# Block attention with routing: normalised rows made by ScalarE instead of VectorE, and VectorE's, ScalarE's and TensorE's lists put in another order

## The chip, the cores and the metric

The kernel runs on one core of one Trainium2 chip. The metric is the time of one execution of the whole program in device microseconds. Three runs of the kernel before took 3877.24, 3883.87 and 3887.21 us; the median is 3883.87 us.

## The reference: what is computed

The program is a network of four layers on 4096 rows of 128 numbers. The change lies in one stage of it, the attention of the first layer, which the kernel runs together with the routing of the mixture of experts that follows it. In the reference, cut to these:

```
x = x + attn(layernorm(x))          # first: blocks of 64 rows, 8 heads of 16
    q, k, v = src @ Wq + bq, src @ Wk + bk, src @ Wv + bv
    probs = softmax(q k^T / 4)      # within each block of 64 rows
    out = (probs @ v) @ Wo + bo
x = x + 0.5 * moe(layernorm(x))     # then: 64 experts, 8 for each row
    gates = softmax(x @ wg.T)
    w, idx = top_k(gates, 8);  w = w / max(sum(w), eps)
    ...                             # rank within each expert, capacity 160
layernorm(x) = (x - mean) / sqrt(var + 1e-5)
```

So each row is normalised twice in this stage: once as input of the attention, and once, after the attention's result has been added to it, as input of the routing and the experts.

## The kernel before, in words

The stage is `block_attention` (L2476). It holds a `BlockAttention` (L2035) and, as its member `r`, a `Routing` (L1755). Each engine runs its own list, written out by hand in the methods `pool`, `sp`, `dve`, `act` and `pe`; they meet through semaphores alone. The attention treats 16 blocks of 256 rows (two tiles of 128), the routing 8 groups of 512 rows (four tiles). Every list runs over the same 31 steps, b = -5 to 25 (`steps`, L2104), and in one step works on different blocks: `real(b + 6)` is the block whose rows are normalised, b + 5 the one whose rows are transposed, b + 4 the one whose queries, keys and values are made, b + 2 the one whose scores and maxima are taken, b the one whose probabilities are made and weighed, b - 1 the one that is finished and added to the state. A routing group is started once its two blocks are finished: `group(b, 3)` is the group whose rows are made and transposed in step b (odd steps from b = 3), `group(b, 4)` the one whose logits and gates are made, `group(b, 5)` the one whose eight experts are chosen, `group(b, 6)` the one whose slots are numbered and whose rows are sent (even steps from b = 6). After step 16 the shared expert runs as well (`shared`, L2114).

VectorE's list (`dve`, L2202) in a step: maxima of the scores (L2169), the routing's rows (L1872), slots (L1919 to L1936), centre (the logits less their maximum, L1881), divide (L2176, L2180), values (L2190), the attention's rows (`dve_rows`, L2161), gates (L1886), choose (L1893 to L1905), weights (L1912 to L1916), finish (the residual sum, L2199), the routing's statistics (L1857) and, in even steps, root (an inverse square root by twelve small operations, L143 to L148 and L174 to L178). The attention's own statistics and roots are made ahead of the loop (`Norms`, L235).

ScalarE's list (`act`, L2294): queries and keys (L2261), probabilities (L2276), the turned result (L2292), the routing's turned rows (`act_front`, L1962), the exponentials of the gates (L1966), the turned maxima (L2268), the turned rows of the attention (L2254), the sums (L2284).

TensorE's list (`pe`, L2434): scores (L2342), queries and keys (L2322), turn (L2381), rank (L2001), logits (L1994), probabilities (L2342), values (L2322), front (the transposes of the routing's rows, L1983), back (L2399), rows (the transposes of the attention's rows, L2331), maxima (L2392), weigh (L2421), out (L2322). An instruction that waits holds up all that stand behind it. Banks are shared: rows of block b + 5 (L2331) wait until VectorE has taken the values of b + 4 out of the same bank; weigh waits until ScalarE has taken front (L1962), VectorE the logits (L1882) and the ranks (L1926) out of the banks that it writes.

GpSimd (`pool`, L2118) adds the output's bias to the state (`pool_residual`, L2101, once the block's rows have been made from it) and sends a group's rows to the experts' table (`pool_send`, L1819): 32 indirect transfers of 128 rows each (L1815). The first three groups are always sent; the others only if an expert still has room, which here holds for one more. SyncE moves queries, keys and maxima between places in memory.

## Time and profile before

| | us |
|---|---|
| median of three runs (lowest, highest) | 3883.87 (3877.24, 3887.21) |
| the profiled execution's own time | 3874.83 |
| span of its profile | 3873.1 |
| busy in the span: TensorE, VectorE, ScalarE, GpSimd | 2752.7, 2056.0, 1398.8, 1888.6 |
| TensorE's mean granted clock, as a share of full speed | 0.813 |
| the stage: first row operation to the end of its shared part | 665.8 to about 1105 |

The profiled execution lies a little under the three timed runs. A row of a timeline gives the start in us from the start of the span, how long it lasted, the engine, the line of the kernel, the operation, what it writes and reads, and how many like it were run together; in square brackets how long the engine had been idle before it and what ended that. PE is TensorE, DVE is VectorE, ACT is ScalarE, POOL is GpSimd.

### The profile page before, as it was taken

The numbers are of one execution on the slowest core, as the hardware profiler recorded it, in microseconds if no ns is written. First come the engines' busy times: TensorE is split into PE (matmuls) and PEld (weight loads), VectorE is DVE, ScalarE is ACT, GpSimd is POOL, SyncE is SP. The second block draws the span as 40 slices with busy tenths as digits, with TensorE's granted clock in tenths as the row PEclk, the third lists the DMA queues.
The fourth block names the chain that finished last, engine by engine and source line by source line (L and its number), as shares of the span: only waits on it lengthen the run. The fifth ranks groups of instructions, "written<-read, shape, count | busy, mean of one in ns | idle before, by whom it ended". The sixth has DMA issues, their size and how long they took to land. (4 is left out here: it accounts for less than half of the span.)

```text
span 3873.1 us, 69226 instructions
## 1 busy us (share of the span) xinstructions
PE 2752.7 (71%) x24495; PEld 1757.3 (45%) x24514; DVE 2056.0 (53%) x6059; ACT 1398.8 (36%) x2956; POOL 1888.6 (49%) x2272
## 2 busy tenths in 40 slices
PE   1223894734689755889998998854588886998763
PEld 1112784422478623455555555444233333554352
DVE  4337334423523264548863776312699998776313
ACT  1111121301212131426653465323667662654323
POOL 5550675254138730229982122355588885133354
PEclk7666997756699977869988898677799997998587
DMA  9000796111049854201000111122111120110123
GB/s 360 32 1 0 180 225 156 44 59 27 26 104 230 194 199 130 118 15 18 18 8 10 20 23 26 35 63 81 65 73 77 55 88 12 20 26 24 34 74 89
DMA packets 222614, 294.17 MB, mean 76 GB/s; under 512 B 36592, under 2 KB 179471, under 8 KB 216176
## 3 DMA queue, kind: packets, MB, share of 16 engines
q1 hardware_dynamic: 168432, 245.65, 20.4%
q0 software_dynamic: 47616, 39.44, 5.3%
q10 hardware_dynamic: 6272, 5.24, 0.6%
q8 instruction: 174, 2.85, 0.3%
q14 instruction: 120, 0.98, 0.1%
HBM read 181.88 MB, written 107.12 MB: 75 GB/s over the span
## 5 line engine op out<-in xcount | busy, mean ns | idle before, releaser
L3673 POOL TENSOR_TENSOR l3am_db<-l3am_du,l3am_bs 128x512 f32<-128x512 f32 x256 | 318.1, 1270 | 45.5 <-DVE l3am_hh L3894 44.7
L4013 PE MATMUL l3am_y<-l3am_hc,ident 128*128 128x512 f32 x512 | 284.5, 640 | 78.4 <-DVE l3am_hc L3902 77.2
L1161 POOL TENSOR_TENSOR l2a_pT<-l2a_pT,kept 128x512 int32<-128x512 int32 x224 | 278.9, 1280 | 68.4 <-ACT l2a_pT L1368 68.4
L3894 DVE TENSOR_TENSOR_SCAN l3am_hh<-l3am_dA,l3am_db 128x512 f32<-128x512 f32 x256 | 300.1, 1209 | 21.3 <-ACT l3am_dA L3803 11.9
L2985 POOL DMA_INDIRECT l0f_table<-l0f1e_y,l0f1e_idx x128 | 179.5, 1402 | 176.9 <-DVE l0f1e_idx L2957 128.3
L2985 POOL DMA_INDIRECT l0f_table<-l0f2e_y,l0f2e_idx x128 | 178.8, 1397 | 177.5 <-DVE l0f2e_idx L2957 133.1
L1249 DVE CUSTOM_DVE_ANT_0 l2a_junk<-l2a_s,addend 128x256 f32<-128x256 f32 x512 | 188.4, 421 | 64.2 <-PE l2a_s L1485 59.0
L1815 POOL DMA_INDIRECT l0f_rows<-l0f1r_row,l0f1r_idx x160 | 157.2, 982 | 112.3 <-issue 77.6
L1242 DVE TENSOR_REDUCE l3f2a_mx<-l3f2a_s 128x2 f32<-128x512 f32 x256 | 166.2, 685 | 53.9 <-PE l3f2a_s L1485 51.8
L1368 ACT ACTIVATE l3f2a_pT<-l3f2a_e 128x512 f32<-128x512 f32 x256 | 141.8, 596 | 145.1 <-PE l3f2a_e L1502 101.2
L1368 ACT ACTIVATE l3f1a_pT<-l3f1a_e 128x512 f32<-128x512 f32 x256 | 141.4, 596 | 139.2 <-PE l3f1a_e L1502 99.1
L1242 DVE TENSOR_REDUCE l3f1a_mx<-l3f1a_s 128x2 f32<-128x512 f32 x256 | 165.5, 685 | 48.8 <-PE l3f1a_s L1485 46.6
L4013 PEld LDWEIGHTS l3am_y<-l3am_hc,ident 128*128 128x128 f32 x512 | 95.7, 200 | 204.8 <-DVE l3am_hc L3902 143.7
L3803 ACT ACTIVATE l3am_dA<-l3am_dl,l3am_al 128x512 f32<-128x512 f32 x256 | 167.2, 682 | 58.5 <-POOL l3am_dl L3662 29.7
L1502 PE MATMUL l2a_e<-l2a_qk 32*128 32x256 f32 x1024 | 180.5, 434 | 10.9 <-DVE l2a_pT L1169 10.9
L1502 PE MATMUL l3f2a_e<-l3f2a_qk 32*128 32x256 f32 x1024 | 182.5, 451 | 2.5 <-issue 2.0
L1485 PE MATMUL l3f2a_s<-l3f2a_qk 32*128 32x256 f32 x1024 | 181.0, 453 | 3.7 <-issue 3.7
L1502 PE MATMUL l3f1a_e<-l3f1a_qk 32*128 32x256 f32 x1024 | 178.5, 440 | 3.0 <-issue 2.3
L1485 PE MATMUL l3f1a_s<-l3f1a_qk 32*128 32x256 f32 x1024 | 175.7, 439 | 2.2 <-issue 1.9
L1485 PE MATMUL l2a_s<-l2a_qk 32*128 32x256 f32 x1024 | 170.4, 445 | 0.0
L3902 DVE TENSOR_TENSOR l3am_hc<-l3am_hh,l3am_c 128x512 f32<-128x512 f32 x256 | 161.4, 672 | 2.7 <-DMA l3f1a_wg<-in_L_ffn_gate_w 1.6
L1815 POOL DMA_INDIRECT l0f_rows<-l0a_row,l0a_idx x128 | 124.6, 974 | 69.4 <-issue 61.1
(807 smaller groups left out, 7002.1 us busy)
## 6 DMA issues: line engine op xcount, KB each, us to landing
l3am_bs<-l3a_b SPq DMA_DIRECT2D x32, 1024.0 KB, 6.7
l0f1m_w<-in_L_ffn_expert_w SPq DMA_DIRECT2D x64, 384.0 KB
l0f2m_w<-in_L_ffn_expert_w SPq DMA_DIRECT2D x64, 384.0 KB
l0f_rows<-blank SPq DMA_DIRECT2D x8, 1930.0 KB, 15.4
l0f1m_w<-in_L_ffn_expert_w SPq DMA_DIRECT2D x64, 192.0 KB
l0f2m_w<-in_L_ffn_expert_w SPq DMA_DIRECT2D x64, 192.0 KB
l1a_top<-l1a_kernel SPq DMA_DIRECT2D x12, 1024.0 KB, 11.9
l3f_rows<-blank SPq DMA_DIRECT2D x8, 1440.0 KB, 12.0
```

Of the source, the lines that this page charges most:

```text
L1161: self.nc.gpsimd.tensor_tensor(t, t, self.kept[:, f // 8 % 2, :].unsqueeze(1).to_broadcast([P, 2, 2 * P]), ALU.mult).then_inc(self.cut_g, 1)
L1242: self.nc.vector.tensor_reduce(self.mx[n % 3][:, t, col:col + 2], self.sb_[f % 3][:, :].rearrange("p (h s) -> p h s", h=2), AX_X, ALU.max) ...
L1249: m = self.nc.vector.tensor_tensor_reduce(out=self.junk[:, 2 * (f % 2) + q, :], in0=self.sb_[f % 3][:, 2 * P * q:2 * P * q + 2 * P], in1=s ...
L1368: self.nc.scalar.activation(self.pT[f % self.NP][:, :], self.eb[f % 3][:, :], ACT.Exp).then_inc(self.p_ready, 1)
L1485: m = self.nc.tensor.matmul(self.sb_[f % 3][:, 2 * P * q:2 * P * q + 2 * P], self.qk[n % 4][rows, s, 0, t * P:(t + 1) * P], self.qk[n % 4] ...
L1502: m = self.nc.tensor.matmul(self.eb[f % 3][:, 2 * P * q:2 * P * q + 2 * P], self.qk[b % 4][rows, s, 1, kh * P:(kh + 1) * P], self.qk[b % 4 ...
L1815: g.indirect_dma_start(out=self.m.rows, out_offset=bass.IndirectOffsetOnAxis(ap=self.idx[u][:, t, j:j + 1], axis=0), in_=self.row[u][:, t, ...
L2985: g.indirect_dma_start(out=tables[p], out_offset=bass.IndirectOffsetOnAxis(ap=idx[u % RING][:, a:a + 1], axis=0), in_=y[u % RING][:, a, :] ...
L3673: G.tensor_tensor(db[j][n % 2][:, :], du[j][k % 2][:, :], bs[s // QUARTER][:, s % QUARTER, :], ALU.mult).then_inc(db_ready[j], 1)
L3803: A.activation(dA[j][n % 2][:, :], dl[j][k % 2][:, :], ACT.Exp, scale=al[:, j, s:s + 1]).then_inc(dA_ready, 1)
L3894: V.tensor_tensor_scan(hh[j][n % 2][:, :], dA[j][n % 2][:, :], db[j][n % 2][:, :], 0.0, ALU.mult, ALU.add).then_inc(h_ready, 1)
L4013: T.matmul(yb[j][:, :], c.ident[:, :], hc[j][n % 2][:, :], start=(s == 0), stop=(s == N - 1)).then_inc(summed, 1)
```

## The change

The rows of both norms are made by ScalarE, as `x * y + shift` with the inverse root `y` as a scale for each row and a shift of `-mean * y`. VectorE makes the shifts: 8 for the routing (`Routing.dve_shift`), two for the attention (`BlockAttention.dve_shift`). `act_normal` makes the attention's two tiles and `Routing.act_rows` the routing's four. The lists become:

- VectorE: maxima, divide, statistics (of the block before: b - 2), root and shift (in the odd step of the group's rows, no longer at the end of the even step ahead of it), values, centre, weights (one step later than before), slots, gates, choose, finish.
- ScalarE: the routing's rows and their turned copy go behind the attention's (turned maxima, turned rows, own rows), ahead of the sums. The first block's rows are made ahead of the fills of `act_setup`.
- TensorE: front goes behind back, rows and maxima, right ahead of weigh.

Some waits are added so that a buffer is not written while it is read. `Routing.dve_rows` stays, for another stage.

```diff
--- before.py
+++ after.py
@@ -1786,6 +1786,7 @@
         self.gT = [ph.sb(f"gT{i}", [P, self.F, GT]) for i in range(2)]
         self.st, self.mv = ph.sb("rst", [P, 2, 6]), ph.sb("rmv", [P, TILES, 2])
         self.rsqrt = Rsqrt(ph, c, "rln", TPG)
+        self.shift, self.shifted = ph.sb("rshift", [P, TPG]), ph.sem("rshifted")
         (self.shared_in, self.consts, self.stats, self.moments, self.rows_ready, self.fronted, self.xT_ready,
          self.l_done, self.l_ready, self.e_ready, self.steps, self.masked, self.before_ready, self.ranked, self.rank_read, self.idx_ready,
          self.least_ready, self.full_ready) = (
@@ -1861,6 +1862,8 @@
 
     def dve_root(self, v, n):
         v.wait_ge(self.moments, TPG * (n + 1))
+        if n:
+            v.wait_ge(self.rows_ready, TPG * n)
         self.rsqrt.dve(v, self.mv[:, TPG * n:TPG * (n + 1), 1], n, 1.0, LN_EPS)
         self.rsqrt.dve_newton(v, n)
 
@@ -1871,6 +1874,22 @@
         for t in range(TPG):
             self.nc.vector.tensor_scalar(self.row[u][:, t, 0:D], self.c.x[:, a + t, :], self.mv[:, a + t, 0:1],
                                          self.rsqrt.y[:, t:t + 1], ALU.subtract, ALU.mult).then_inc(self.rows_ready, 1)
+
+    def dve_shift(self, v, n):
+
+        if n:
+            v.wait_ge(self.rows_ready, TPG * n)
+        v.wait_ge(self.rsqrt.solved, n + 1)
+        self.nc.vector.scalar_tensor_tensor(out=self.shift[:, :], in0=self.mv[:, TPG * n:TPG * (n + 1), 0], scalar=-1.0,
+                                            in1=self.rsqrt.y[:, :], op0=ALU.mult, op1=ALU.mult).then_inc(self.shifted, 1)
+
+    def act_rows(self, a, n):
+        u = n % self.DEPTH
+        a.wait_ge(self.shifted, n + 1)
+        a.wait_ge(self.rows_free, n + 1)
+        for t in range(TPG):
+            self.nc.scalar.activation(self.row[u][:, t, 0:D], self.c.x[:, TPG * n + t, :], ACT.Identity,
+                                      bias=self.shift[:, t:t + 1], scale=self.rsqrt.y[:, t:t + 1]).then_inc(self.rows_ready, 1)
 
     def spread(self, a):
         return a.unsqueeze(2).to_broadcast([P, TPG, self.E])
@@ -1909,6 +1928,7 @@
 
     def dve_weights(self, v, n):
         V, u, E = self.nc.vector, n % self.DEPTH, self.E
+        v.wait_ge(self.rows_free, n + 1)
         self.step(v, V.tensor_reduce(self.total[:, :], self.top[:, :, :], AX_X, ALU.add))
         self.step(v, V.tensor_scalar(self.total[:, :], self.total[:, :], 2.0 ** -23, None, ALU.max))
         self.step(v, V.reciprocal(self.total[:, :], self.total[:, :]))
@@ -2066,6 +2086,7 @@
          self.qkT_ready, self.v_done, self.v_ready) = (
             ph.sem(s) for s in ("made", "rows", "xb_ready", "turned", "xnT_ready", "qk_done",
                                 "qkT_ready", "v_done", "v_ready"))
+        self.shift, self.shifted = ph.sb("shift", [P, TILES]), ph.sem("shifted")
         self.first_made = ph.sem("first_made")
         self.qk_in = [ph.sem(f"qk_in{i}") for i in range(2)]
         self.mx_in = [ph.sem(f"mx_in{i}") for i in range(2)]
@@ -2153,13 +2174,12 @@
 
 
 
-    def dve_rows(self, v, n):
-        self.norms.wait(v, 2 * n + 1)
-        if n >= 2:
-            v.wait_ge(self.turned, n - 1)
-        for t in range(2 * n, 2 * n + 2):
-            self.nc.vector.tensor_scalar(self.xn[n % 2][:, t % 2, :], self.c.x[:, t, :], self.norms.mv[:, t, 0:1],
-                                         self.norms.y[:, t:t + 1], ALU.subtract, ALU.mult).then_inc(self.rows, 1)
+    def dve_shift(self, v, part):
+
+        self.norms.wait(v, (self.norms.head, TILES)[part] - 1)
+        a, b = ((0, self.norms.head), (self.norms.head, TILES))[part]
+        self.nc.vector.scalar_tensor_tensor(out=self.shift[:, a:b], in0=self.norms.mv[:, a:b, 0], scalar=-1.0,
+                                            in1=self.norms.y[:, a:b], op0=ALU.mult, op1=ALU.mult).then_inc(self.shifted, 1)
 
     def dve_maxima(self, v, n):
         v.wait_ge(self.s_done, n + 1)
@@ -2202,36 +2222,36 @@
     def dve(self, v):
         r = self.r
         self.norms.dve(v, 0)
-        self.dve_rows(v, 0)
+        self.dve_shift(v, 0)
         self.norms.dve(v, 1)
         r.dve_start(v)
         for b in self.steps():
             to_row, to_gate, to_choose, to_slot = (self.group(b, n) for n in (3, 4, 5, 6))
             if self.real(b + 2):
                 self.dve_maxima(v, b + 2)
+            if self.real(b - 1):
+                self.dve_divide(v, b - 1)
+            if self.real(b - 2):
+                v.wait_ge(self.finished, b - 1)
+                r.dve_stats(v, b - 2)
             if to_row is not None:
-                r.dve_rows(v, to_row)
-            if to_slot is not None:
-                r.dve_slots(v, to_slot)
+                r.dve_root(v, to_row)
+                r.dve_shift(v, to_row)
+            if self.real(b + 4):
+                self.dve_values(v, b + 4)
+            if b == -3:
+                self.dve_shift(v, 1)
             if to_gate is not None:
                 r.dve_centre(v, to_gate)
-            if self.real(b - 1):
-                self.dve_divide(v, b - 1)
-            if self.real(b + 4):
-                self.dve_values(v, b + 4)
-            if self.real(b + 6):
-                self.dve_rows(v, b + 6)
+            if to_slot is not None:
+                r.dve_weights(v, to_slot)
+                r.dve_slots(v, to_slot)
             if to_gate is not None:
                 r.dve_gates(v, to_gate)
             if to_choose is not None:
                 r.dve_choose(v, to_choose)
-                r.dve_weights(v, to_choose)
             if self.real(b - 1):
                 self.dve_finish(v, b - 1)
-                v.wait_ge(self.finished, b)
-                r.dve_stats(v, b - 1)
-            if self.group(b, 2) is not None:
-                r.dve_root(v, self.group(b, 2))
             if self.shared(b) is not None:
                 r.dve_shared(v, self.shared(b))
         r.dve_add(v, GROUPS - 1)
@@ -2246,6 +2266,14 @@
                      ).then_inc(self.first_made, 1)
         A.activation(self.qk[0][:, :, 1, :], c.nil[:, 0:4 * P].rearrange("p (s n) -> p s n", s=2), ACT.Copy, bias=1.0
                      ).then_inc(self.first_made, 1)
+
+    def act_normal(self, a, n):
+        a.wait_ge(self.shifted, self.norms.part(2 * n) + 1)
+        if n >= 2:
+            a.wait_ge(self.turned, n - 1)
+        for t in range(2 * n, 2 * n + 2):
+            self.nc.scalar.activation(self.xn[n % 2][:, t % 2, :], self.c.x[:, t, :], ACT.Identity,
+                                      bias=self.shift[:, t:t + 1], scale=self.norms.y[:, t:t + 1]).then_inc(self.rows, 1)
 
     def act_rows(self, a, n):
         a.wait_ge(self.turned, n + 1)
@@ -2293,6 +2321,8 @@
 
     def act(self, a, ready):
         r = self.r
+        self.act_normal(a, 0)
+        self.act_setup()
         for b in self.steps():
             if b == -4:
                 ready()
@@ -2302,14 +2332,17 @@
                 self.act_probs(a, b)
             if self.real(b - 1):
                 self.act_back(a, b - 1)
-            if self.group(b, 3) is not None:
-                r.act_front(a, self.group(b, 3))
             if self.group(b, 4) is not None:
                 r.act_exp(a, self.group(b, 4))
             if self.real(b + 2):
                 self.act_maxima(a, b + 2)
             if self.real(b + 5):
                 self.act_rows(a, b + 5)
+            if self.real(b + 6):
+                self.act_normal(a, b + 6)
+            if self.group(b, 3) is not None:
+                r.act_rows(a, self.group(b, 3))
+                r.act_front(a, self.group(b, 3))
             if self.real(b):
                 self.act_sums(a, b)
             if self.shared(b) is not None:
@@ -2452,14 +2485,14 @@
                 self.pe_probs(pe, b)
             if self.real(b + 4):
                 self.pe_values(pe, b + 4)
-            if self.group(b, 3) is not None:
-                r.pe_front(pe, self.group(b, 3))
             if self.real(b - 1):
                 self.pe_back(pe, b - 1)
             if self.real(b + 5):
                 self.pe_rows(pe, b + 5)
             if self.real(b + 2):
                 self.pe_maxima(pe, b + 2)
+            if self.group(b, 3) is not None:
+                r.pe_front(pe, self.group(b, 3))
             if self.real(b):
                 self.pe_weigh(pe, b)
             if self.real(b - 1):
@@ -2517,7 +2550,6 @@
                 a.wait_ge(weights, 64)
                 a.wait_ge(ready, 1)
 
-            at.act_setup()
             at.act(a, queries)
 
         @block.tensor
```

## Rows read from the trace of the kernel before

**Rows 1.** Timeline of VectorE, start and duration in us: maxima of b = 2, 3, 4, statistics
```profile
713.28 1.39 DVE L2169 TENSOR_REDUCE l0a_mx<-l0a_strip 128x4 f32<-128x256 f32 x4
...
720.42 0.49 DVE L1857 BATCH_NORM_STATS2 l0a_rst<-x_state 128x6 f32<-128x128 f32 x2
...
723.48 1.42 DVE L2169 TENSOR_REDUCE l0a_mx<-l0a_strip 128x4 f32<-128x256 f32 x4
...
731.07 1.39 DVE L2169 TENSOR_REDUCE l0a_mx<-l0a_strip 128x4 f32<-128x256 f32 x4
```
**Rows 2.** Timeline of GpSimd: the first of 32 transfers of each send
```profile
757.72 1.08 POOL L1815 DMA_INDIRECT l0f_rows<-l0a_row,l0a_idx  x1 [0.16 <-issue]
...
821.25 0.99 POOL L1815 DMA_INDIRECT l0f_rows<-l0a_row,l0a_idx  x1 [0.15 <-issue]
...
883.39 0.99 POOL L1815 DMA_INDIRECT l0f_rows<-l0a_row,l0a_idx  x1 [8.27 <-DVE l0a_idx L1933]
...
946.97 0.97 POOL L1815 DMA_INDIRECT l0f_rows<-l0a_row,l0a_idx  x1 [22.98 <-issue]
```
**Rows 3.** Timeline of TensorE: its first matmuls after a send, and the bursts
```profile
758.29 0.42 PE L2421 MATMUL l0a_acc<-l0a_pT,l0a_va 64*32 64x64 f32 x3 [0.32 <-issue]
...
803.03 0.75 PE L2342 MATMUL l0a_strip<-l0a_qk 32*64 32x64 f32 x25 [1.14 <-issue]
...
928.84 1.25 PE L2342 MATMUL l0a_strip<-l0a_qk 32*64 32x64 f32 x58 [0.44 <-issue]
...
992.12 1.01 PE L2342 MATMUL l0a_strip<-l0a_qk 32*64 32x64 f32 x40 [0.45 <-issue]
```
**Rows 4.** Groups of the stage by line: the two kinds of rows
```profile
L2161 DVE TENSOR_SCALAR l0a_xn<-x_state,carried_mv,carried_y 128x128 f32<-128x128 f32 x32 | 9.5, 341 | 3.8 <-PEq L47 3.8
L1872 DVE TENSOR_SCALAR l0a_row<-x_state,l0a_rmv,l0a_rln_y 128x128 f32<-128x128 f32 x32 | 8.9, 342 | 0.1
```
**Rows 5.** Timeline of ScalarE in another stage: rows made with a column's scale and shift
```profile
2730.83 1.63 ACT L3721 ACTIVATE l3am_xn<-x_state,l3am_shift,l3am_ln_y 128x128 f32<-128x128 f32 x4
```
**Rows 6.** Timeline of VectorE: weights to finish of b = 5; maxima to values, b = 10
```profile
748.96 0.18 DVE L1912 TENSOR_REDUCE l0a_total<-l0a_top 128x4 f32<-128x32 f32 x1
...
750.00 0.42 DVE L2199 TENSOR_TENSOR x_state<-l0a_back,x_state 128x256 f32<-128x256 f32 x1
...
879.08 1.38 DVE L2169 TENSOR_REDUCE l0a_mx<-l0a_strip 128x4 f32<-128x256 f32 x4
...
882.42 0.18 DVE L1933 TENSOR_SCALAR l0a_idx<-l0a_last 128x32 uint32<-128x32 f32 x1
882.51 0.42 DVE L1881 TENSOR_REDUCE l0a_rmx<-l0a_acc 128x4 f32<-128x256 f32 x1
...
883.31 0.25 DVE L2176 RECIPROCAL l0a_rz<-l0a_back 128x16 f32<-128x16 f32 x1
...
883.93 0.41 DVE L2190 TENSOR_TENSOR l0a_va<-l0a_front,l0a_bv 128x256 f32<-128x256 f32 x1
```
**Rows 7.** Timeline of all engines: values to turned rows; front, its copy, scores; values
```profile
716.36 0.42 DVE L2190 TENSOR_TENSOR l0a_va<-l0a_front,l0a_bv 128x256 f32<-128x256 f32 x1 [1.07 <-PE l0a_front L2322]
...
718.08 0.36 ACT L2254 ACTIVATE l0a_xnT<-l0a_front 128x256 f32<-128x256 f32 x1
...
726.50 0.66 PE L1983 MATMUL l0a_acc<-ident,l0a_row 128*128 128x128 f32 x4
...
727.69 0.59 ACT L1962 ACTIVATE l0a_xT<-l0a_acc 128x512 f32<-128x512 f32 x1
...
729.79 0.92 PE L2342 MATMUL l0a_strip<-l0a_qk 32*64 32x64 f32 x64
...
734.71 0.42 DVE L2190 TENSOR_TENSOR l0a_va<-l0a_front,l0a_bv 128x256 f32<-128x256 f32 x1
```
**Rows 8.** Timeline after the fourth send: front of b = 13, its finish
```profile
998.55 1.11 PE L1983 MATMUL l0a_acc<-ident,l0a_row 128*128 128x128 f32 x4
...
1003.43 0.42 DVE L2199 TENSOR_TENSOR x_state<-l0a_back,x_state 128x256 f32<-128x256 f32 x1 [0.88 <-PE l0a_back L2322]
```

## The prediction

> **What bounds the kernel now.** I read the windows of the block-attention stage first (660 to 1105 us of the span), then the timeline of each engine in it, then the rows of single operations. The profiled execution took 3874.83 us (span 3873.1 us), 9 us under the median of 3883.87 us; I add the difference worked out in it to the median. All the changed code runs in this stage, and what follows it starts when the stage ends.
>
> The reader is to see two regimes. In the first, from the first maxima to 757 us, one step of the loop (one block of 256 tokens) takes 7.6 us (b = 3, 723.48 to 731.07) to 10.2 us (b = 2, 713.28 to 723.48) [rows 1]. b = 2 is the longer because VectorE does statistics and root there, 3.06 us between 720.42 and 723.48, ahead of the maxima that TensorE waits for [rows 1]. In the second, GpSimd sends a group's 32 scatters, four times, from 757.72, 821.25, 883.39 and 946.97 us [rows 2]. Then TensorE gets its instructions slowly: three matmuls at 758.29, single ones later, until a burst at 803.03; for the third send the burst is at 928.84 [rows 3]. That is 45.3 and 45.45 us after the first descriptor, whatever else is ready. The four sends are 63.5, 62.1 and 63.6 us apart: 45.3 us of starvation and some 18 us in which the rest of a step and part of the next are done. What the change is worth must be read in those 18 us, in the steps before the first send, and in the tail.
>
> **Removed from VectorE.** 32 row operations of the routing (8.9 us) and 32 of the attention (9.5 us), for ten small ones of some 0.18 us [rows 4]. That would be worth 18.4 - 1.8 = 16.6 us only if VectorE's work alone set the pace. I credit nothing for it by itself: I follow the chain instead.
>
> **Added to ScalarE.** The same operation, 128x128 with scale and bias from a column, stands in another stage: four take 1.63 us [rows 5], so two some 0.87. TensorE's transposes of the attention's rows are a step behind their making, so those two are hidden as far as TensorE goes; the routing's four are not. GpSimd's residual, and so its send, waits for the two as well, but in the step of a send the indices come later. At the stage's start 0.3 us more for the first rows, and the fills now behind them, are covered by the weights, which TensorE waits for anyway. No queue of transfers is moved. Of the new waits, VectorE's root waits for the rows of the group before (two steps old) and weights for a free row buffer (eight for eight groups): neither holds anything. ScalarE's four rows wait for the shift, and behind them in its list stand front's copy, which weigh waits for, and the sums, which the next turn waits for.
>
> **The odd step (b = 3, 5, ... with a routing group's rows).** Root and shift now stand ahead of the values, and the routing's rows at the end of ScalarE's list, so the parts line up. From the start of the maxima: maxima 1.4 and divide 0.62 (883.31 to 883.93) to 2.0 [rows 6]; statistics and root 3.06 to 5.05; shift to 5.3; values at 5.3. From values to the end of ScalarE's copy of the turned rows passes 2.08 us (716.36 to 718.44) [rows 7]: 7.35. The attention's two rows, overlapping a little, to 8.15, the routing's four to 9.7. TensorE's front follows, and in program order stands before weigh, out and the next scores, since weigh writes the bank that front used. From front to the next maxima b = 3 took 4.57 us (726.50 to 731.07); 0.5 of that was ScalarE being late with the copy (it starts at 727.69, front ends at 727.16), and 0.15 VectorE being late after the scores ended at 730.71 [rows 7, 1]. That leaves 3.9: the next maxima come at 13.65. Before, b = 3 took 7.6 us.
>
> **The even step.** Values can start 3.9 us in (734.71 less 731.07, plus what the statistics no longer take from the maxima's start and the ranks) [rows 7, 1]. Then centre 0.8 (882.51 to 883.31), weights 1.04 (748.96 to 750.00), and slots, 2.1 (from 879.08 to the indices' end at 882.60, less the maxima) [rows 6]: indices at 8.2; the third send began 0.8 after them (883.39), so the send starts 9.0 into the step. Without slots, at b = 4, weigh waits for centre (5.0) and the step is some 7.8 us by the same 2.4 from weigh to the next maxima.
>
> **The sum.** To the first send, from the maxima of b = 2 at 713.28: b = 2 without statistics and root 7.6 (they began at 720.42, and the next scores end some 0.5 later), then 13.65, 7.8, 13.65, 9.0, together 51.7 us against 44.4 (757.72): **+7.3**. At a send TensorE is now past weigh and out and into the scores, so it starves further on. How far it gets in the shadow is not shown by any row; the most there could be is the whole odd step, the least the scores alone. At the first burst 25 of the 64 scores were left, at the third 58 [rows 3]: with 16 of out and, as an estimate, 20 of weigh it did some 75 matmuls in one shadow and 42 in the other. Scores, queries and keys, and the turn need some 84 and the next probabilities 64; I take it that about 40 of the 84 are done before it slows, and that the burst finds it at the end of the probabilities, the value nearest to those counts. Root and shift are then done in the shadow, as root is today. From the burst to the next maxima: values 0.65, then the 8.35 us of the odd step from values on, and 2.4 because TensorE's groups are slower after a shadow (front 1.11 against 0.66) [rows 8, 7]: 11.5. Period 45.35 + 11.5 + 9.0 = 65.85, against 63.5, 62.1 and 63.6: **+8.3**. (In the third the missing rows of blocks past 15 save about what the fourth send's check costs.) After the fourth send, from the burst to the residual sum took 11.3 us (992.12 to 1003.43) [rows 3, 8]; now 8.6, as weigh and out of the step before are done: -2.7. In the four steps from there to the front of the last group, b = 15 becomes 1.9 us longer (turn and divide, some 1.3, now ahead of statistics and root; ScalarE's four rows 0.5 longer than VectorE's), b = 17 0.7, and the two even steps 0.3 and 0.6, with weights (1.04) ahead of slots and partly under cover: estimates by the same chain, +3.5. Behind it TensorE is busy without a gap in the shared part, unchanged. Sum +7.3 + 8.3 - 2.7 + 3.5 = **+16.4 us**: 3891 us on the profiled execution, 3900 us on the median.
>
> **The rivals.** Everything hangs on where TensorE stands at the burst.
> (a) Faster: instructions come a whole stretch ahead, so that TensorE slows only after the odd step's front. Root, ScalarE's rows and front are then all hidden, and the burst needs just weigh, out, scores, 3.6 us, in place of 11.5: 3 x 7.9 and some 6 in the tail less, 16.4 - 29.7 = -13.3: 3871 us. Against it: TensorE slowed at 758.29, 0.6 us after the first descriptor of 757.72 [rows 2, 3]; a long stretch in hand would have carried it further. It decides if the shadow holds 100 matmuls more than I take.
> By the Trainium skill, Runtime: NRT & Kernel Launch, section Instruction fetch mechanics, a sequencer fetches the next block of 256 instructions while it executes the current one, mostly hidden; by that this rival would hold, and the time would be its 3871 us. The slow matmuls of this trace disagree.
> (b) Faster: VectorE's total sets every step, and 16.6 us go: 3867 us. For it: the indices, centre, divide and values of b = 10 follow one another without a gap, 882.42 to 883.93 [rows 6]. Against: front and weigh stand behind ScalarE's list, whatever VectorE has left.
> (c) About the same: the burst finds TensorE 3 us further along, behind rows and maxima: -12, so +4.4: 3888 us.
> (d) Slower still: only the scores are done in the shadow, and the odd step runs whole and slow, 15.7 in place of 11.5: 3 x 4.2 and 4 in the tail more, +33: 3917 us.
> That the change does not do what it says (no load of another function table, say) I see no ground for: this stage's copies and biased copies stand side by side with no load between them.
>
> **How the numbers follow.** My forecast 0.47, (d) 0.15, (c) 0.26, (a) 0.08, (b) 0.04. What a measurement can tell from no change is 0.3%, 11.7 us: 3872.2 to 3895.5 us. Slower: 0.47 + 0.15 = 0.62; same: 0.26; faster: 0.12. The range leaves out (a), (b) and the upper half of (d): 3873 to 3915 us; the forecast's own, 3894 to 3906 us.
>
> **What would show it.** Right: the timeline of an unstarved odd step has values some 5.3 us behind the start of the maxima, ScalarE's four rows behind its two, front of TensorE waiting for them, and 13 to 14 us from maxima to maxima; even steps near 8 us without slots; first send near 765 us; sends some 66 us apart; bursts still 45 us after a send. Wrong: odd steps under 11 us, sends under 63 us apart (TensorE found far along at the burst), or a shadow that is not 45 us long.

## Result and the profile after

The changed kernel took 3904.57 us (median of 10 runs, 3897.07 to 3911.32) against 3879.51 us (10 runs, 3874.83 to 3888.21) for the kernel before: a ratio of 1.0062, 95% interval 1.0050 to 1.0074, some 25 us slower. The prediction was 3900 us, worked out as +16.4 us. By the time itself it is 4.6 us off, by the change 8.7: the kernel before measured 4.4 us lower in the ten runs than in the three from which the prediction started, so part of the nearness is luck. The profiled execution of the changed kernel has a span of 3897.2 us, 24.1 us more than that of before.

The stage runs from its first transposes to its last residual sum. These are its two ends in the timeline of the kernel before:

```profile
666.48 0.69 PE L2331 MATMUL l0a_front<-ident,l0a_xn 128*128 128x128 f32 x2 [36.77 <-DVE l0a_xn L2161]
...
1103.55 0.69 DVE L1949 SCALAR_TENSOR_TENSOR x_state<-l0a_back,x_state 128x512 f32<-128x512 f32 x1 [3.04 <-PE l0a_back L2024]
```

And this is the timeline of the changed kernel, rows of several engines in order of time (its lines lie up to 33 further down in the file):

```profile
662.64 0.69 PE L2364 MATMUL l0a_front<-ident,l0a_xn 128*128 128x128 f32 x2 [37.86 <-ACT l0a_xn L2275]
...
708.64 1.42 DVE L2189 TENSOR_REDUCE l0a_mx<-l0a_strip 128x4 f32<-128x256 f32 x4 [0.39 <-PE l0a_strip L2375]
...
716.04 1.42 DVE L2189 TENSOR_REDUCE l0a_mx<-l0a_strip 128x4 f32<-128x256 f32 x4 [0.39 <-PE l0a_strip L2375]
...
721.43 0.16 DVE L1883 SCALAR_TENSOR_TENSOR l0a_rshift<-l0a_rmv,l0a_rln_y 128x4 f32<-128x4 f32 x1
721.51 0.42 DVE L2210 TENSOR_TENSOR l0a_va<-l0a_front,l0a_bv 128x256 f32<-128x256 f32 x1
...
723.49 0.36 ACT L2282 ACTIVATE l0a_xnT<-l0a_front 128x256 f32<-128x256 f32 x1
...
723.75 0.86 ACT L2275 ACTIVATE l0a_xn<-x_state,l0a_shift,carried_y 128x128 f32<-128x128 f32 x2
724.52 1.63 ACT L1891 ACTIVATE l0a_row<-x_state,l0a_rshift,l0a_rln_y 128x128 f32<-128x128 f32 x4
...
726.20 1.12 PE L2003 MATMUL l0a_acc<-ident,l0a_row 128*128 128x128 f32 x4 [3.03 <-ACT l0a_row L1891]
...
731.54 1.42 DVE L2189 TENSOR_REDUCE l0a_mx<-l0a_strip 128x4 f32<-128x256 f32 x4 [0.77 <-PE l0a_strip L2375]
...
764.65 1.08 POOL L1816 DMA_INDIRECT l0f_rows<-l0a_row,l0a_idx  x1 [1.15 <-issue]
...
773.83 1.12 PE L2414 MATMUL l0a_back<-ident,l0a_oU 128*128 128x128 f32 x4
...
801.59 0.47 ACT L2289 ACTIVATE l0a_qkT<-l0a_front,l0a_bqs 128x256 f32<-128x256 f32 x1 [37.13 <-issue]
...
809.54 0.26 DVE L2196 RECIPROCAL l0a_rz<-l0a_back 128x16 f32<-128x16 f32 x1 [29.05 <-remote]
...
810.24 0.80 PE L2375 MATMUL l0a_strip<-l0a_qk 32*64 32x64 f32 x32 [0.35 <-issue]
...
810.97 1.08 PE L2355 MATMUL l0a_front<-l0a_wv,l0a_xnT 128*32 128x128 f32 x16
...
813.51 0.42 DVE L2210 TENSOR_TENSOR l0a_va<-l0a_front,l0a_bv 128x256 f32<-128x256 f32 x1
...
823.54 1.42 DVE L2189 TENSOR_REDUCE l0a_mx<-l0a_strip 128x4 f32<-128x256 f32 x4 [0.77 <-PE l0a_strip L2375]
...
832.97 1.07 POOL L1816 DMA_INDIRECT l0f_rows<-l0a_row,l0a_idx  x1 [1.07 <-DVE l0a_idx L1953]
...
901.50 1.07 POOL L1816 DMA_INDIRECT l0f_rows<-l0a_row,l0a_idx  x1 [15.29 <-DVE l0a_idx L1953]
...
966.66 0.97 POOL L1816 DMA_INDIRECT l0f_rows<-l0a_row,l0a_idx  x1 [24.49 <-issue]
...
1056.14 1.12 PE L2003 MATMUL l0a_acc<-ident,l0a_row 128*128 128x128 f32 x4 [8.79 <-ACT l0a_row L1891]
...
1124.59 0.69 DVE L1969 SCALAR_TENSOR_TENSOR x_state<-l0a_back,x_state 128x512 f32<-128x512 f32 x1 [3.04 <-PE l0a_back L2044]
```

| stretch of the stage, us | before | after | change | predicted |
|---|---|---|---|---|
| first transposes to the maxima of b = 2 | 46.8 | 46.0 | -0.8 | 0 |
| from there to the first send | 44.4 | 56.0 | +11.6 | +7.3 |
| first to fourth send, three periods | 189.3 | 202.0 | +12.8 | +8.3 |
| fourth send to the front of the last group | 88.1 | 89.5 | +1.3 | +0.8 |
| from there to the last residual sum | 68.4 | 68.5 | 0 | 0 |
| the stage | 437.1 | 462.0 | +24.9 | +16.4 |

The reader is to see three things. First, the unstarved odd step b = 3: the values at 721.51, 5.5 us behind the start of the maxima, since root and shift stand ahead of them; then the turned rows (723.49), ScalarE's own two rows (723.75), its four for the routing (724.52 to 726.15), and TensorE's front at 726.20, which had waited 3.03 us for those rows, where front of before had no such wait [rows 7]. The next maxima come at 731.54, 15.5 us behind 716.04; the even step from there to 739.44 takes 7.9 us. Second, the sends: 68.3, 68.5 and 65.2 us apart, where before they were 63.5, 62.1 and 63.6 [rows 2]; the burst still comes 45.6 us behind the first descriptor. Third, the engines in the first shadow: TensorE had made the turn by 774.95, but VectorE, whose divide waits for the turn and was free after its maxima, starts it at 809.54, 29.05 us later (the view names only "remote"), and ScalarE takes up queries and keys at 801.59 after 37.13 us for which the view shows no cause ("issue"). That reaches TensorE too: in the first three shadows its probabilities waited 5.7, 10.4 and 8.3 us for VectorE's late maxima.

Windows of the same odd step (PEclk is the granted clock as a share of full speed):

```profile
core 0: us, PE busy (x) PEld busy (x) DVE busy (x) ACT busy (x) POOL busy (x), PEclk, DMA share, GB/s
716.00:722.00 6.00, 3.68 (x102) 2.24 (x102) 5.21 (x24) 2.33 (x7) 0.00 (x0) 0.98 0.17 38
722.00:726.00 4.00, 1.09 (x4) 0.54 (x4) 0.00 (x0) 2.79 (x8) 0.72 (x1) 0.50 0.08 21
726.00:731.50 5.50, 4.52 (x152) 3.45 (x156) 0.42 (x1) 1.40 (x4) 0.00 (x0) 0.50 0.01 3
```

TensorE's clock is at half, the lower level of 1.2 GHz, behind its wait for the values, and stays there up to the next maxima: front takes 1.12 us, where it was 0.66 in [rows 7].

### The profile page after: what moved, and what is told of

Read it like the earlier page. It is cut to its first block and busy times, and to the rows that moved or that the text cites. A ratio compares the mean times of both kernels' runs of the same rounds, so it can differ in the third digit from the quotient of the medians.

```text
span 3897.2 us, 69267 instructions
## 1 busy us (share of the span) xinstructions
PE 2762.4 (71%) x24495; PEld 1756.6 (45%) x24514; DVE 2040.2 (52%) x6005; ACT 1424.0 (37%) x3020; POOL 1888.9 (48%) x2272
## 5 line engine op out<-in xcount | busy, mean ns | idle before, releaser
L1161 POOL TENSOR_TENSOR l2a_pT<-l2a_pT,kept 128x512 int32<-128x512 int32 x224 | 278.8, 1281 | 68.4 <-ACT l2a_pT L1368 68.4
L1249 DVE CUSTOM_DVE_ANT_0 l2a_junk<-l2a_s,addend 128x256 f32<-128x256 f32 x512 | 188.4, 421 | 64.2 <-PE l2a_s L1485 59.0
L1816 POOL DMA_INDIRECT l0f_rows<-l0a_row,l0a_idx x128 | 124.8, 975 | 79.8 <-issue 63.5
```

Of the source, the lines that this page charges most:

```text
L1161: self.nc.gpsimd.tensor_tensor(t, t, self.kept[:, f // 8 % 2, :].unsqueeze(1).to_broadcast([P, 2, 2 * P]), ALU.mult).then_inc(self.cut_g, 1)
L1249: m = self.nc.vector.tensor_tensor_reduce(out=self.junk[:, 2 * (f % 2) + q, :], in0=self.sb_[f % 3][:, 2 * P * q:2 * P * q + 2 * P], in1=s ...
L1816: g.indirect_dma_start(out=self.m.rows, out_offset=bass.IndirectOffsetOnAxis(ap=self.idx[u][:, t, j:j + 1], axis=0), in_=self.row[u][:, t, ...
```

## Experiments

Ratios are to the kernel before, run on the same chip, with their 95% intervals; the chips differ by some 20 us, so absolute times of different experiments are not set side by side. The theory: the makers of the rows cost nothing, their new places cost, as a serial chain from values to weigh. The rivals: ScalarE as the maker costs; root ahead of the values is the whole cost; VectorE's total sets the pace.

**One maker alone, and both makers with the old order.** e3 is the kernel before with only the attention's own rows by ScalarE. e4 has both kinds by ScalarE, but the places of before: root at the end of the even step, the routing's rows behind queries and keys.

```diff
@@ e4, ScalarE's list (before + act_normal, as in the change) @@
                 self.act_queries_keys(a, b + 4)
+            if self.group(b, 3) is not None:
+                r.act_rows(a, self.group(b, 3))
             if self.real(b):
                 self.act_probs(a, b)
@@ e4, VectorE's list @@
                 r.dve_root(v, self.group(b, 2))
+                r.dve_shift(v, self.group(b, 2))
```

> The kernel before with one part alone: ScalarE makes the attention's own rows (two a step), no list is otherwise changed. Theory: VectorE's rows stood behind the values where TensorE did not wait for them, so 0 to -4 us: 3875 to 3880 us. Rival, VectorE's total sets every step: 9.5 us less, 3870 us or under. Rival, ScalarE's longer duration per row (some 480 ns for 340) is what costs: 3884 us or more.

> The kernel before with both kinds of rows made by ScalarE, and the order of the lists kept: root and shift at the end of the even step, ScalarE's four routing rows behind queries and keys and ahead of the probabilities, front early on TensorE. Theory (the makers cost nothing, the moved places cost): rows done by some 1.7 us behind the start of the maxima, before they were at 2.4; VectorE's 1.1 us ahead of divide is gone; up to 1 us less in each pair of steps: 3868 to 3880 us. Rival, ScalarE making the rows is what costs: 3890 us or more.

Measured: e3 1.0000 (0.9986 to 1.0014), e4 0.9995 (0.9982 to 1.0009). Timeline of e4 in its step b = 3:

```profile
719.84 1.65 ACT L1891 ACTIVATE l0a_row<-x_state,l0a_rshift,l0a_rln_y 128x128 f32<-128x128 f32 x4 [1.16 <-DVE l0a_rshift L1883]
...
722.73 0.66 PE L2003 MATMUL l0a_acc<-ident,l0a_row 128*128 128x128 f32 x4
```

ScalarE is through with the four rows before the probabilities are there, and front runs behind the values without a wait, in 0.66 us. So neither the longer duration of a row on ScalarE nor the added shifts cost anything that the measurement can tell, and VectorE's total does not set the pace here either: 16.6 us off it gave nothing that can be told in e4.

**The place in the lists.** Four kernels move one thing each in the changed kernel. e1: root and shift behind the values. e2: VectorE makes the routing's rows again, behind the values; root and front stay. f1: ScalarE keeps them, but ahead of its turned copies. e5: statistics, root and shift at the end of the even step.

```diff
@@ f1, ScalarE's list @@
+            if self.group(b, 3) is not None:
+                r.act_rows(a, self.group(b, 3))
             if self.real(b + 2):
                 self.act_maxima(a, b + 2)
             if self.real(b + 5):
                 self.act_rows(a, b + 5)
+            if self.group(b, 3) is not None:
+                r.act_front(a, self.group(b, 3))
             if self.real(b + 6):
                 self.act_normal(a, b + 6)
-            if self.group(b, 3) is not None:
-                r.act_rows(a, self.group(b, 3))
-                r.act_front(a, self.group(b, 3))
@@ e1, VectorE's list @@
-            if to_row is not None:
-                r.dve_root(v, to_row)
-                r.dve_shift(v, to_row)
             if self.real(b + 4):
                 self.dve_values(v, b + 4)
...
+            if to_row is not None:
+                r.dve_root(v, to_row)
+                r.dve_shift(v, to_row)
@@ e5, VectorE's list, behind finish; the two steps taken out ahead of the values @@
+                r.dve_stats(v, b - 1)
+            if self.group(b, 2) is not None:
+                r.dve_root(v, self.group(b, 2))
+                r.dve_shift(v, self.group(b, 2))
@@ e2, VectorE's list, behind the values; act_rows of the routing taken out of ScalarE's @@
+            if to_row is not None:
+                r.dve_rows(v, to_row)
```

> The changed kernel with VectorE's root and shift put behind the values in the odd step. Theory (a serial chain: values, turned copies, ScalarE's own rows, ScalarE's four routing rows, front, weigh): unstarved odd steps get shorter by some 1.5 us (values 3.9 us behind the maxima, when TensorE has them, in place of 5.5; shift then at 6.9, rows to 8.6 in place of 10.1), twice before the first send and about three times in the tail; between sends nothing, since root there lies in the shadow of the transfers: 3904.6 - 5 to 8, so 3897 to 3900 us. Rival, root ahead of values is the whole cost: 3880 us. Rival, VectorE's total sets every step: no change, 3904 us.

> The changed kernel, but the routing's rows made by VectorE again, right behind the values; TensorE's front stays where the change put it, root stays ahead of values. Theory (the place at the end of ScalarE's list costs most): front can start some 7.3 us behind the maxima in place of 10.2, and TensorE waits less before it, so odd steps are 2.9 to 4.3 us shorter, twice before the first send, some 2.5 to 3 us after each of three bursts, 4 us in the tail: 17 to 23 us less, 3881 to 3888 us. Rival, VectorE's total sets every step: 8.9 us of work more, 3905 to 3913 us. Rival, root ahead of values is the whole cost: no change, 3904 us.

> The changed kernel with one thing moved: ScalarE's four routing rows stand ahead of its turned copies, front's copy right behind these, its own two rows last. ScalarE still makes all rows, root and TensorE's lists stay where the change put them. Theory (the place in ScalarE's list costs, not the maker): front starts some 7.3 us behind the maxima in an unstarved odd step in place of 10.2, weigh at 8.5 to 9 in place of 12; 15 to 20 us less than the changed kernel, 3884 to 3890 us. Rival, ScalarE as the maker costs: 3904 us, no change.

> The changed kernel with statistics, root and shift back at the end of the even step (as in the kernel before), all else as changed: ScalarE's routing rows stay last in its list, front stays late. The trace of the changed kernel showed divide, statistics, root and shift running only at the burst (divide at 809.54, shift at 813.41, burst at 810.24), not in the shadow as I had taken it. Theory (that root behind the burst is what made its periods too long): with root done ahead of the shadow the values come about 1 us behind the burst in place of 3.3 to 4.1, so sends stand 65 to 66.5 us apart in place of 68.3 and 68.5; the unstarved odd step falls from 15.5 to 12.5 to 13.5 us, the even step grows by up to 2.6 us (root ahead of the maxima that TensorE waits for), so to the first send little changes: in all 6 to 12 us less than the changed kernel, a ratio to the kernel before of 1.003 to 1.0047. Rival, root at the burst is hidden by TensorE's own slow groups: the periods stay over 68 us, ratio 1.005 to 1.007.

| kernel | ratio | b = 2 to first send, us | sends apart, us |
|---|---|---|---|
| changed | 1.0062 (1.0050 to 1.0074) | 56.0 | 68.3, 68.5, 65.2 |
| e1 | 1.0053 (1.0037 to 1.0070) | 51.6 | 67.5, 68.2, 66.3 |
| e5 | 1.0058 (1.0038 to 1.0078) | 57.7 | 67.4, 67.9, 64.2 |
| e2 | 1.0012 (0.9998 to 1.0026) | 48.6 | 66.8, 63.9, 62.5 |
| f1 | 1.0017 (1.0004 to 1.0030) | 51.2 | 64.9, 64.9, 63.4 |

Timeline of f1 in its step b = 3 (maxima from 706.72):

```profile
712.32 1.65 ACT L1891 ACTIVATE l0a_row<-x_state,l0a_rshift,l0a_rln_y 128x128 f32<-128x128 f32 x4 [0.75 <-DVE l0a_rshift L1883]
...
714.01 0.66 PE L2003 MATMUL l0a_acc<-ident,l0a_row 128*128 128x128 f32 x4 [0.62 <-ACT l0a_row L1891]
...
715.46 1.17 PE L2455 MATMUL l0a_acc<-l0a_pT,l0a_va 64*32 64x64 f32 x64 [0.78 <-ACT l0a_xT L1982]
...
718.90 1.42 DVE L2189 TENSOR_REDUCE l0a_mx<-l0a_strip 128x4 f32<-128x256 f32 x4 [0.77 <-PE l0a_strip L2376]
```

The routing's rows now start behind the shift at once; front is 7.3 us behind the maxima in place of 10.2 and weigh 8.7 in place of 12.1. With the same engine making the rows, three quarters of the loss are gone (1.0062 to 1.0017); e2, with the other engine, gives much the same. So the place at the end of ScalarE's list is what costs most; the 0.0017 that f1 keeps no run splits further. Root's place decides little: e1 gains 4.4 us before the first send (I had expected 3) and nothing in the tail (I had expected some 4); by its time it is not told from the changed kernel. e5 is a miss: I had expected 6 to 12 us less than the changed kernel and sends 65 to 66.5 us apart. Timeline of e5 around its first burst:

```profile
773.93 0.16 DVE L1883 SCALAR_TENSOR_TENSOR l0a_rshift<-l0a_rmv,l0a_rln_y 128x4 f32<-128x4 f32 x1
...
815.08 1.07 PE L2374 MATMUL l0a_strip<-l0a_qk 32*64 32x64 f32 x45 [0.34 <-issue]
...
817.23 0.42 DVE L2210 TENSOR_TENSOR l0a_va<-l0a_front,l0a_bv 128x256 f32<-128x256 f32 x1 [1.30 <-PE l0a_front L2354]
...
837.09 1.07 POOL L1816 DMA_INDIRECT l0f_rows<-l0a_row,l0a_idx  x1 [1.06 <-DVE l0a_idx L1953]
```

Root lies in the shadow there (shift at 773.93), and the values follow the burst by 2.15 us in place of 3.27, now behind TensorE alone, though the burst still had 45 probabilities to do in place of 32; but the next maxima to the send take 10.0 us in place of 9.4, and before the first send the even step b = 4 grows to 11.1 us while the odd ones shrink to 14.0 and 13.3. What one step gained the next one paid.

**The clock.** w1 keeps TensorE at work where it waits, with transposes of the identity whose results are not used.

```diff
+            if self.group(b, 3) is not None:
+                r.pe_fill(pe, self.group(b, 3), 11)
             if self.real(b + 5):
                 self.pe_rows(pe, b + 5)
             if self.real(b + 2):
                 self.pe_maxima(pe, b + 2)
             if self.group(b, 3) is not None:
+                r.pe_fill(pe, self.group(b, 3), 20)
                 r.pe_front(pe, self.group(b, 3))
```

> The changed kernel with TensorE kept at work where it waits in the odd step: 11 transposes of the identity ahead of the attention's rows and 20 ahead of front, all into the bank that front overwrites. Theory (the 1.5 us by which the unstarved odd step ran over my 13.65 come from TensorE running front, weigh, out and scores at the lower level of its clock after it has stood idle): the granted clock of that stretch is 1.0 or near it in place of 0.5, front takes 0.66 us in place of 1.12, weigh 0.86 in place of 1.17, scores 0.92 in place of 1.29, and b = 3 takes 13.8 to 14.2 us in place of 15.5; over the kernel 3 to 8 us less than the changed kernel, so 17 to 22 us above the kernel before. Rival, these matmuls are slow for another reason: their durations stay, and the odd step stays at 15.5 us or grows.

Windows of its step b = 3, then rows of its timeline, front there and two places in b = 5:

```profile
core 0: us, PE busy (x) PEld busy (x) DVE busy (x) ACT busy (x) POOL busy (x), PEclk, DMA share, GB/s
720.54:726.60 6.06, 4.86 (x114) 3.45 (x112) 5.21 (x24) 2.33 (x7) 0.00 (x0) 1.00 0.18 42
726.60:730.25 3.65, 2.80 (x25) 2.52 (x25) 0.00 (x0) 2.94 (x8) 0.72 (x1) 1.00 0.04 11
730.25:734.00 3.75, 2.97 (x152) 2.41 (x156) 0.44 (x2) 1.26 (x3) 0.00 (x0) 1.00 0.02 4
```

```profile
730.25 0.66 PE L2003 MATMUL l0a_acc<-ident,l0a_row 128*128 128x128 f32 x4 [0.85 <-ACT l0a_row L1891]
...
744.38 0.64 PE L2361 MATMUL l0a_front<-l0a_xnT,l0a_wk 128*32 128x256 f32 x8 [1.04 <-issue]
...
759.00 0.46 PE L2381 MATMUL l0a_strip<-l0a_qk 32*64 32x64 f32 x25 [1.66 <-issue]
```

With the clock at 1.00 front takes 0.66 us and weigh 0.85, and the step takes 13.44 us (720.54 to 733.98) in place of 15.5, 0.45 us of it ahead of front and 1.61 behind: in this step the clock is the cause of the difference. The kernel gains nothing that can be told (1.0060, 1.0039 to 1.0080), where I had expected 3 to 8 us: in b = 5, at the same full clock, TensorE stands still twice, 1.04 and 1.66 us, with no cause in the view, and the step takes 16.7 us. Whether the added instructions bring these gaps stays open.

**Without the transfers.** n1 and n2 are the kernels before and after without the indirect transfers of the routing. The cut lies in the class `Routing`, which an earlier stage uses too, so that stage's are gone as well and this one starts 125 to 130 us earlier; the check for room in the experts goes with them, and the experts' rows are not filled.

```diff
-            self.pool_scatter(g, n, self.early[n % 2])
...
-        with g.If(least < self.CAP):
-            self.pool_scatter(g, n, self.sent)
-            g.wait_ge(self.sent, self.PER * (n - self.SURE + 1))
```

> The kernel before without the indirect transfers of the first layer's attention stage (the experts find no rows sent by it); read the stage alone, against the same cut of the changed kernel. From the first matmul of the stage to its last residual sum 437 us before; without four starved stretches 300 to 330 us. Pairs of an odd and an even step some 18 to 20 us.

> The changed kernel without the indirect transfers of the same stage. Theory: every odd step from b = 3 to 15 then shows the whole chain, 15.5 us, every even step 8 to 9.5, a pair 23.5 to 25, and the stage is 30 to 40 us longer than the kernel before without transfers, against 24.9 us with them: the shadow of the transfers hides a third of it. Rival, VectorE's total sets every step: the stage is shorter than that of before by some 10 us or more.

Timelines, first of n1, then of n2: first transposes, maxima of b = 3 and 7, last residual sum.

```profile
536.53 0.69 PE L2319 MATMUL l0a_front<-ident,l0a_xn 128*128 128x128 f32 x2 [36.60 <-DVE l0a_xn L2149]
...
594.62 1.42 DVE L2157 TENSOR_REDUCE l0a_mx<-l0a_strip 128x4 f32<-128x256 f32 x4
...
633.33 1.42 DVE L2157 TENSOR_REDUCE l0a_mx<-l0a_strip 128x4 f32<-128x256 f32 x4
...
804.31 0.69 DVE L1937 SCALAR_TENSOR_TENSOR x_state<-l0a_back,x_state 128x512 f32<-128x512 f32 x1 [3.04 <-PE l0a_back L2012]
```

```profile
538.01 0.69 PE L2352 MATMUL l0a_front<-ident,l0a_xn 128*128 128x128 f32 x2 [38.01 <-ACT l0a_xn L2263]
...
588.84 1.42 DVE L2177 TENSOR_REDUCE l0a_mx<-l0a_strip 128x4 f32<-128x256 f32 x4 [0.55 <-PE l0a_strip L2363]
...
638.76 1.42 DVE L2177 TENSOR_REDUCE l0a_mx<-l0a_strip 128x4 f32<-128x256 f32 x4 [0.48 <-PE l0a_strip L2363]
...
830.50 0.69 DVE L1957 SCALAR_TENSOR_TENSOR x_state<-l0a_back,x_state 128x512 f32<-128x512 f32 x1 [3.04 <-PE l0a_back L2032]
```

The stage takes 267.8 and 292.5 us, one execution each. For n1 I had expected 300 to 330: against 437.1 us with transfers, each of the four sends costs (437.1 - 267.8) / 4 = 42 us, more than I had taken. The difference between the kernels is 24.7 us, where I had expected 30 to 40. Step by step the price is near what I had expected: two pairs, b = 3 to 7, take 38.7 us in n1 and 49.9 in n2, 5.6 us more for a pair. What I had left out are steps in which the changed kernel is the quicker one: b = 2 (7.6 against 10.4 us) and, in these executions, the start (43.3 against 47.7 us to the maxima of b = 2). The four pairs from b = 3 to 10 cost 23.3 us, the pair behind them 1.2, and all that follows 7.5. The start lies ahead of every send, and in the profiled executions of all these kernels it takes from 42.5 to 47.7 us without a pattern. Behind it the difference is 29.2 us without transfers and 25.7 with them: whether the shadow hides these 3.5 us or nothing is not shown, but it is far from the third that I had expected.

**Off the chain.** x1 is e1 with front and its copy one step later, ahead of the turn, so that weigh of the odd step no longer waits for the routing's rows; these stand last in ScalarE's odd step. x2 is x1 with VectorE making all rows. x3 is x1 with root, shift, choose and weights ahead of the values in b = 7 to 13.

```diff
@@ x1, TensorE's list (the even step) @@
                 self.pe_queries_keys(pe, b + 4)
...
+            if self.group(b, 4) is not None:
+                pe.wait_ge(self.acc_read, 2 * min(b, self.NB))
+                r.pe_front(pe, self.group(b, 4))
             if self.real(b - 1):
                 self.pe_turn(pe, b - 1)
...
-            if self.group(b, 3) is not None:
-                r.pe_front(pe, self.group(b, 3))
             if self.real(b):
                 self.pe_weigh(pe, b)
@@ x1, weigh of the odd step @@
-        if self.group(n, 3) is not None:
-            pe.wait_ge(self.r.xT_ready, self.group(n, 3) + 1)
@@ x1, ScalarE's list: the copy behind queries and keys of the even step @@
+            if self.group(b, 4) is not None:
+                r.act_front(a, self.group(b, 4))
@@ x3, VectorE's list, ahead of the values @@
+            early = 7 <= b < 15
+            if to_row is not None and early:
+                r.dve_root(v, to_row)
+                r.dve_shift(v, to_row)
+            if to_choose is not None and early:
+                r.dve_choose(v, to_choose)
+                r.dve_weights(v, to_choose)
```

> The changed kernel with the routing's rows off the path: root and shift behind the values, ScalarE's four rows at the very end of its odd step, TensorE's front and its copy in the next even step ahead of the turn, so weigh of the odd step no longer waits for them. Theory: odd steps 7.6 us (b = 3) to 9.3 us (with choose, then VectorE's own work is the bound), even steps 8 to 9.6; first send 42 us behind the maxima of b = 2 (56.0 in the changed kernel, 44.4 before), sends 60 to 63 us apart; 3870 to 3882 us, no slower than before. Rival, the front's copy and the logits now stand in a row ahead of weigh in the even step and cost there what was saved: 3890 us or more.

> The lists of the version with front a step later, but VectorE makes both kinds of rows. It tells whether moving the rows to ScalarE is worth anything once they are off TensorE's path. VectorE has 16.6 us more over the stage. Where VectorE's own work ends the odd step (b = 5: 9.8 us from maxima to maxima with it busy 7.9 us) 2 us more per odd step come to light, in some seven of them, partly in the shadow of the transfers: 6 to 14 us more than that version, so a ratio to the kernel before of 0.999 to 1.001. Rival, the place of front alone made the gain: 0.9976 again, within 0.001.

> The version with front a step later, and besides: in the odd steps that start in the shadow of a send (b = 7 to 13) root, shift, choose and weights of VectorE stand ahead of the values, so they are done while TensorE starves; weights are back in the choose step everywhere. Theory: from burst to the next maxima 5 us in place of 7.5, the send 1 us earlier in the even step: sends 58 to 59 us apart in place of 61.7, some 10 us less over three periods: a ratio to the kernel before of 0.994 to 0.9965. Rival, TensorE sets the pace behind the burst and VectorE's steps were hidden: sends 60.7 us apart or more, ratio 0.997 to 0.998.

Measured: x1 0.9976 (0.9960 to 0.9991), x2 0.9994 (0.9983 to 1.0005), x3 0.9964 (0.9951 to 0.9977). Timeline of x1, the maxima of b = 3 and 4, ScalarE's rows and TensorE's front of the second group, and the first two sends:

```profile
704.95 1.42 DVE L2189 TENSOR_REDUCE l0a_mx<-l0a_strip 128x4 f32<-128x256 f32 x4 [0.50 <-PE l0a_strip L2376]
...
712.85 1.42 DVE L2189 TENSOR_REDUCE l0a_mx<-l0a_strip 128x4 f32<-128x256 f32 x4 [0.41 <-PE l0a_strip L2376]
...
728.86 1.63 ACT L1891 ACTIVATE l0a_row<-x_state,l0a_rshift,l0a_rln_y 128x128 f32<-128x128 f32 x4
...
730.63 0.63 PE L2003 MATMUL l0a_acc<-ident,l0a_row 128*128 128x128 f32 x4
...
739.99 1.08 POOL L1816 DMA_INDIRECT l0f_rows<-l0a_row,l0a_idx  x1 [1.14 <-issue]
...
801.83 1.07 POOL L1816 DMA_INDIRECT l0f_rows<-l0a_row,l0a_idx  x1 [1.06 <-DVE l0a_idx L1953]
```

b = 3 takes 7.9 us, the first send is 42.5 us behind the maxima of b = 2 (697.47), the sends are 61.8, 61.8 and 61.7 us apart: x1 is faster than both kernels. x2 against x1 is what ScalarE's making would be worth once it is off the chain: 0.0018, some 7 us, but the intervals just overlap, so it is not shown; x2's sends are 65.2, 64.9 and 62.3 us apart. x3's time falls in the theory's range, but its sends are 61.5, 61.4 and 60.0 us apart, the first two as the rival has it (60.7 or more), none as the theory (58 to 59): in the shadow VectorE's choose and weights take from 770.70 to 795.86 us, and behind the burst TensorE's groups come first. x3 is not told from x1.

## Why the prediction came out as it did

The change was 8.5 us larger in the profiled executions than the sum of +16.4: 4.3 before the first send, 4.5 in the three periods and 0.5 in the tail, less 0.8 at the start.

**The chain: right.** Values behind root and shift, ScalarE's four rows behind its two, front of TensorE waiting for them, weigh behind front: the trace shows each of these links, and f1 and e2 show that taking the routing's rows out of the end of that list takes most of the loss away. e4 and f1 show that it is the place and not the maker.

**The odd step, 13.65 us predicted, 15.5 measured: mis-sized.** Up to the end of ScalarE's rows I was 0.4 us short (9.7 against 10.1 us). From front to the next maxima I took the 4.57 us of b = 3 of before less 0.65, 3.9 us; it took 5.34. That came from a step in which TensorE had not waited. Here it had, its clock was at the lower level, and every matmul of front, weigh, out and scores was longer. w1 shows it: at full clock front comes 9.7 us behind the maxima, the next maxima 3.7 behind front, and the step is 13.44 us. Two such steps and 0.6 us in the send's step make the 4.3 us before the first send.

**Even steps and the shadow's length: right.** 7.9 us against 7.8 at b = 4; bursts 45.3 to 45.6 us behind the sends.

**"Root and shift are then done in the shadow, as root is today": wrong for the first three sends.** At the first burst VectorE had only just begun to divide, though its input was there 35 us earlier; only at the fourth was the shift (1004.32) ahead of the burst (1011.95). TensorE's position was missed as well: the bursts found 32, 40, 36 and 28 of the 64 probabilities still to do, not the end of them. Here the working slipped, for its own counts say so: 40 of the 84 matmuls before TensorE slows and some 75 behind that leave 33 of the probabilities. Measured at the first send were 43 and 73. From burst to values I had 0.65 us; it took 3.3, 4.1 and 4.0 us. At the first, TensorE was through with the values at 812.05, 1.8 us behind the burst, and VectorE took them at 813.51, behind root and shift: 1.5 of the 3.3 us are root's. From burst to the next maxima it took 13.3, 14.1 and 11.2 us against 11.5: 4.1 of the 4.5 us over the three periods, less than a fall back to the whole odd step of rival (d).

**The tail: right**, +1.3 against +0.8 us, and in its parts. From the burst to the residual sum of b = 13 it took 9.2 us (1011.95 to 1021.18) in place of 11.3, so -2.1 against -2.7; from there to the front of the last group 35.0 in place of 31.7, so +3.3 against +3.5.

**The rivals.** (a), instructions a whole stretch ahead, fell: TensorE slows in the scores at 765.97, 1.3 us behind the first descriptor, where in the kernel before it slowed in weigh, 0.6 us behind it [rows 3]; root, ScalarE's rows and front come after the first three bursts. By the Trainium skill, Runtime: NRT & Kernel Launch, section Instruction fetch mechanics, the next page of instructions is fetched while the current one runs, and the cost is mostly hidden. While these transfers run the trace shows no such hiding, and not for TensorE alone: ScalarE stood idle for 37.13 us, and for 27 of them its input, TensorE's queries and keys, was there. That it is the fetching which is late is not shown; the view names no cause. (b), VectorE's total, fell in e3 and e4; x2 hints that it counts once the chain is gone. (c) and (d) took TensorE's position at the burst for the whole question; it stood 28 to 40 matmuls short of where I had it, and VectorE's position mattered beside it.

## What to carry to other kernels

Before work is moved to an engine with time to spare, look at who waits for it and what stands ahead of it in that engine's list: here the kernel lost 25 us with the four operations at the end of the list and some 7 with them further up, and with their reader moved a step later and root behind the values it was faster than before. A step's price taken from a trace in which TensorE ran without a wait can be too low for a chain that makes it wait, since its clock may fall as well: here 1.6 us of a step of 15.5 behind front. And work is not hidden by a stalled stretch just because its engine is idle in it: see first whether that engine gets any work done there.

## What was not expected of the hardware

While GpSimd's indirect transfers run, not only TensorE but VectorE and ScalarE too take up instructions late: 29.05 us of idle time ahead of VectorE's divide and 27 us ahead of ScalarE's queries and keys, with their inputs ready. Why is open. Each send of 32 transfers costs the stage some 42 us in either kernel, (437.1 - 267.8) / 4 and (462.0 - 292.5) / 4.

Two waits of the same length left TensorE's clock differently. In b = 3 of the changed kernel it had stood 1.77 us for the values, and the granted clock went from 0.98 (716 to 722 us) to 0.50 at once. In f1 it had stood 1.79 us at the same place, the clock was still 1.00 (711 to 713 us), front ran in 0.66 us, and only weigh, behind two more short waits (0.62 and 0.78 us), ran at the lower level (1.17 us).

One execution does not stand for the median here: e3's profiled execution has a stage of 429.1 us, 8 us less than the one of before, while the timed ratio is 1.0000. The stage's rows say where time goes; the ratios above rest on the timed runs, and differences of a few us between the stages of single executions are not told from that.
